# Turning the routing weights of four token tiles in one transpose, and the routed bias as one product

## What was changed

The weights of all four tiles are turned by one transpose: `wts` read as 128 tokens x 32 (tile, expert) gives 32 partitions x 128 tokens. The biases lie in SBUF as a matrix of 32 rows and four blocks of 128 columns: block j holds the biases in rows 8j to 8j+7 and zeros elsewhere. One product of 32 rows and 512 columns gives the bias of all four tiles. GpSimd fills the matrix with zeros at the start, and four transfers in place of one bring the biases in after that.

```diff
-        b2_s = sb("b2_s", [NE, D])
-        wtsT = sb("wtsT", [NE, T])
+        b2_s = sb("b2_s", [TT * NE, TT, D])
+        wtsT = sb("wtsT", [TT * NE, P])
@@ SyncE
             sp.dma_start(X[:], x.rearrange(by_tile, p=P)).then_inc(x_in, 16)
-            sp.dma_start(b2_s[:], b2).then_inc(b2_in, 16)
+            sp.wait_ge(b2_blank, 1)
+            for j in range(TT):
+                sp.dma_start(b2_s[j * NE:(j + 1) * NE, j, :], b2).then_inc(b2_in, 16)
@@ GpSimd
             pool.memset(K[:, 2, 0:1], 1.0).then_inc(fills, 1)
+            pool.memset(b2_s[:], 0.0).then_inc(b2_blank, 1)
@@ ScalarE
                 if e == AFTER_WEIGHTS:
                     act.wait_ge(wtsT_ready, 1)
-                    act.activation(wtsT[:], bank[0:NE, MISC, :], ACT.Identity, scale=ALPHA).then_inc(wtsT_done, 1)
+                    act.activation(wtsT[:], bank[0:TT * NE, MISC, 0:P], ACT.Identity, scale=ALPHA).then_inc(wtsT_done, 1)
@@ TensorE
                 if e == AFTER_WEIGHTS:
                     pe.wait_ge(wts_done, 1)
-                    for j in range(TT):
-                        last = pe.transpose(bank[0:NE, MISC, j * P:(j + 1) * P], wts[:, j, :], ident)
-                    last.then_inc(wtsT_ready, 1)
+                    pe.transpose(bank[0:TT * NE, MISC, 0:P], wts[:].rearrange("p t e -> p (t e)"),
+                                 ident).then_inc(wtsT_ready, 1)
                 if e == AFTER_BIAS:
-                    pe.wait_ge(b2_in, 16)
+                    pe.wait_ge(b2_in, 16 * TT)
                     pe.wait_ge(wtsT_done, 1)
-                    for j in range(TT):
-                        last = pe.matmul(bank[:, MISC, j * D:(j + 1) * D], wtsT[:, j * P:(j + 1) * P], b2_s[:],
-                                         start=True, stop=True)
-                    last.then_inc(bias_done, 1)
+                    pe.matmul(bank[:, MISC, :], wtsT[:], b2_s[:].rearrange("p t d -> p (t d)"),
+                              start=True, stop=True).then_inc(bias_done, 1)
```

More of the change, by code:

```diff
@@ L179, in build @@
         b2_in = sem("b2_in")
+        b2_blank = sem("b2_blank")
         w1_in = [sem(f"w1_in{e}") for e in range(NE // 2)]
```

## What the kernel has to compute

```python
def _moe(t, gate_w, gate_b, mlp1_w, mlp1_b, mlp2_w, mlp2_b):
    logits = t @ gate_w + gate_b
    top_v, top_i = jax.lax.top_k(logits, K)            # K = 2 of E = 8
    probs = jax.nn.softmax(top_v, axis=-1)
    w = jnp.zeros((T, E), t.dtype).at[jnp.arange(T)[:, None], top_i].set(probs)
    def body(acc, ew):
        w1, b1, w2, b2, we = ew
        h = _swiglu(t @ w1 + b1)
        y = h @ w2 + b2
        return (acc + we[:, None] * y, None)
```

## Where the time went without the edit

| | before |
|---|---|
| median of 3 runs (lowest to highest) | 77.57 us (77.52 to 77.84) |
| the profiled execution, its own time | 77.54 us |
| span of its slowest core | 75.8 us |
| TensorE busy | 65.8 us (87%) |
| VectorE busy | 59.1 us (78%) |
| ScalarE busy | 42.8 us (57%) |
| GpSimd busy | 12.3 us (16%) |
| routing-weight transposes, line 1068 | 4 products, 43.9 to 44.5 us of the span |
| routed bias, line 1074 | 4 products (8 records), 47.2 to 48.4 us of the span |

### One profiled run, no edit

One profiled execution on the slowest core, in us unless ns is written; L12 is line 12 of the kernel. 1 busy time (PEld: TensorE's weight loads), 2 busy tenths in 40 slices (PEclk: granted clock), 3 DMA queues, 4 the chain that ended last, 5 costly groups with the idle time before them and its releaser, 6 DMA issues.

```text
span 75.8 us, 1305 instructions; the slowest of 8 cores (74.9 to 75.8 us)
## 1 busy us (share of the span) xinstructions
PE 65.8 (87%) x426; PEld 47.4 (63%) x426; DVE 59.1 (78%) x227; ACT 42.8 (57%) x75; POOL 12.3 (16%) x28
## 2 busy tenths in 40 slices
PE   3996699798883999799999999999999999999600
PEld 1332473635123524599888876888779999999500
DVE  4087398999997898572999999844998997899860
ACT  6107789947695032688799999399994000030120
POOL 3039700000020347000740000000000000030140
PEclk9999999999999559999999999999999999999999
DMA  0957999996000000000000000000000000000202
GB/s 2 252 34 242 385 292 288 231 318 227 2 0 0 0 0 0 0 0 4 9 0 0 0 0 0 0 0 0 4 0 0 0 9 0 0 0 5 64 0 69
DMA packets 2406, 4.62 MB, mean 61 GB/s; under 512 B 216, under 2 KB 1504, under 8 KB 2272
## 3 DMA queue, kind: packets, MB, share of 16 engines
q1 hardware_dynamic: 2400, 4.54, 21.3%
HBM read 4.28 MB, written 0.26 MB: 60 GB/s over the span
## 4 chain that ended last, share of the span: by engine, by line
PE 62%; DVE 20%; ACT 4%; DMA 4%; issue 3%; POOL 2%; POOLq 1%
PE bank L1024 18%; PE bank L1000 11%; PE bank L1005 10%; PE bank L1001 10%; PE bank L881 4%; DMA XL<-in_x 4%; PE bank L949 3%; ACT L427 2%; PE bank L1074 1%; DVE q L635 1%; PE bank L959 1%; DVE q L637 1%; DVE st L522 1%; PE bank L1058 1%; DVE p L603 1%
## 5 line engine op out<-in xcount | busy, mean ns | idle before, releaser
L881 PE MATMUL bank<-idle 128*128 128x512 bf16 x48 | 13.6, 434 | 1.7 <-DVE idle L549 1.2
L1024 PEld LDWEIGHTS bank<-w_s,lin 128*128 128x128 f32 x128 | 14.4, 192 | 0.1
L1024 PE MATMUL bank<-w_s,lin 128*128 128x128 f32 x128 | 14.5, 275 | 0.0
L1000 PE MATMUL bank<-tT_hi,w_hi 128*128 128x512 f32 (+1 forms) x34 | 13.3, 393 | 0.4 <-ACT tT_hi L467 0.4
L1001 PE MATMUL bank<-tT_hi,w_lo 128*128 128x512 f32 (+1 forms) x34 | 12.9, 382 | 0.0
L1005 PE MATMUL bank<-tT_lo,w_hi 128*128 128x512 f32 (+1 forms) x34 | 12.7, 383 | 0.0
L484 ACT ACTIVATE glu<-bank,b1g 128x512 f32<-128x512 f32 x16 | 10.9, 689 | 2.4 <-PE bank L1005 2.3
L881 PEld LDWEIGHTS bank<-idle 128*128 128x128 bf16 x48 | 4.9, 111 | 10.0 <-issue 3.8
L478 ACT ACTIVATE lin<-bank,b1l 128x512 f32<-128x512 f32 x16 | 10.9, 689 | 0.2
L803 DVE SCALAR_TENSOR_TENSOR acc<-bank,wts,acc 128x128 f32<-128x128 f32 x32 | 9.9, 346 | 1.1
L788 DVE SCALAR_TENSOR_TENSOR lin<-glu,lin 128x1024 f32<-128x1024 f32 (+1 forms) x9 | 9.9, 1105 | 0.8
(11 more groups left out here) (141 smaller groups left out, 83.6 us busy)
## 6 DMA issues: line engine op xcount, KB each, us to landing
w_s<-in_w SPq DMA_DIRECT2D x4, 512.0 KB, 9.4
w_s<-in_w SPq DMA_DIRECT2D x1, 1024.0 KB, 13.5
third_s<-in_third SPq DMA_DIRECT2D x1, 364.0 KB, 6.3
XL<-in_x SPq DMA_DIRECT2D x1, 256.0 KB, 3.2
X<-in_x SPq DMA_DIRECT2D x1, 256.0 KB, 13.4
second_s<-in_second SPq DMA_DIRECT2D x1, 128.0 KB, 4.4
out<-fin SPq DMA_DIRECT2D x1, 128.0 KB, 1.8
out<-fin SPq DMA_DIRECT2D x2, 64.0 KB, 1.6
```

Source lines behind the costliest of these rows:

```text
L881: pe.matmul(bank[:, to, :], idle[:, 0:P], idle[:], start=True, stop=True)
L1000: pe.matmul(dst, w1_hi[:, e, c], tT_hi[:, t], start=True, stop=False)
L1024: return pe.matmul(to, hid[:, e, h, j * P:(j + 1) * P], w2_s[:, e, h * D:(h + 1) * D], start=(h == 0), stop=(h == HB - 1))
```

## Expected

TensorE was taken to set the pace, with ScalarE behind it. Transposes 0.33 us less plus bias products 0.2 us less gave 0.53 us less, 77.57 to about 77.05 us, range 76.8 to 77.4 us.

## Measured

New time over old: 0.9968, so close to no change.

The changed kernel took 77.26 us (median of 21 runs, 77.08 to 77.77), the kernel before 77.52 us in the same series. The ratio is 0.9968, with a 95% interval from 0.9956 to 0.9981; it leaves out the executions in which the cores of a die ran longer at a lower granted clock, as happens now and then with either kernel. That is 0.25 us less (0.15 to 0.34), about half of the 0.52 us that the prediction set between 77.57 and 77.05 us.

What follows compares the result with a forecast made beforehand.

Steps and rivals of the forecast that it cites:

- What bounds: Where the change acts: TensorE sets the pace without pause, ScalarE follows, idle 1.29 us behind the bias products.
- The transposes: On TensorE's chain: four pieces of 0.11 us, 0.44 us in all, become one; 0.33 us less.
- The bias products: On TensorE's chain: eight passes, 1.08 us, become two passes of 512 columns, 0.88 us; 0.2 us less.
- by columns: Wide bias product: a 512-column pass takes four times 0.107 to 0.112 us, 0.43 to 0.45 us, 0.88 us for both.
- The first-layer product behind the bias: On TensorE's chain: takes 0.43 us instead of 0.23, a restart taken as staying.
- GpSimd's blanking of the bias matrix: Near 1.2 us of the span, before GpSimd has other work: about 0.7 us, three times as wide as K's memset.
- ScalarE's copy of the turned weights: ScalarE's eviction, 0.57 us for 512 columns: shrinks, off the chain.
- the forecast's strongest way to a slower kernel: Wide product at half the granted clock: two passes about 2 us, time 78.1 us; slower by over 0.5% 0.04.

## Afterwards

### Why the prediction was right or wrong

The main cause of the measured outcome is the transposes. One in place of four takes 0.11 us of TensorE's path instead of 0.44, in a stretch in which TensorE alone sets the pace. The wide bias product gave 0.03 us. With four transposes put back into the changed kernel, and nothing else, it took 77.44 us, a ratio of 0.9996 (0.9977 to 1.0015) to the kernel before; with the one transpose kept and the wide bias product cut into four, it took 77.15 us, a ratio of 0.9959 (0.9941 to 0.9978). The two differ by 0.29 us, and their twelve runs each do not cross. The whole change measured 0.9968 (0.9956 to 0.9981).

The forecast was 77.05 us, range 76.8 to 77.4 us, from 0.33 us less at the transposes and 0.2 us less at the bias product. The measured 77.26 us lies in the range because the range left room for a term to miss, not because the sum was right: the larger chance, 0.68, was on more than 0.5% less, and 0.3% less was measured.

- What bounds: the forecast had TensorE in one stream set the pace, with ScalarE behind it. Right. ScalarE still waited 1.26 us for it behind the bias product, and a wide bias product issued twice lengthened the path by its full 0.86 us.
- The transposes: 0.33 us less was forecast, 0.33 us was measured. Right.
- The bias products: 0.2 us less was forecast (1.08 to 0.88 us), 0.03 us less was measured (1.08 to 1.05 us, on all eight cores). This is the step that failed. The forecast divided 1.08 us by eight passes, got 0.135 us, and took the distance to the second layer's 0.112 us as a cost of each pass that a wide product escapes. It is a cost paid once: 0.19 us for a first weight load that does not run under the product ahead (an exposed load). The rest is columns, 1024 in either form; the wide bias product issued twice cost 1.91 us, 0.86 for the second. So "by columns" was the right rate for the two passes, 0.86 us, and the entry had to be added to it.
- The first-layer product behind the bias, which takes 0.43 us instead of the usual 0.23: forecast to stay, and it stayed, 0.44 us. But it was noted without its cause, which is the same as that of the entry. Asking why the product behind takes 0.2 us longer would have pointed to the 0.2 us in front. With the bias product padded with zeros from 32 to 128 rows both exposed loads went: 0.86 and 0.23 us, and the kernel took 76.74 us, a ratio of 0.9909 (0.9873 to 0.9944).
- Off the path: GpSimd's blanking of the bias matrix took 0.52 us at 1.15 us of the span (0.7 was forecast, as three times the 0.24 us of a memset a third as wide), ScalarE's copy of the turned weights 0.25 us instead of 0.57. Neither shows on the path, as forecast.
- The clock: the forecast's strongest way to a slower kernel was a wide product at half the granted clock. It did not happen. From 43 to 50 us of the span the granted clock was 1.00 (the 2.4 GHz level) in every microsecond, and its two passes took 0.86 us behind the entry.

The path of TensorE got 0.33 + 0.03 = 0.36 us shorter, and the times fell by 0.25 us (0.15 to 0.34). The trace of each core shows the 0.36 us: from the first product of the first layer to the last instruction the slowest core took 42.17 us before and 41.81 us after. That the time fell a little less is not explained; what one execution of each shows is that the slowest core came to that first product at 31.63 us before and 31.71 us after. Within one execution the start of the bias products differs by almost 0.9 us between cores before the change (46.39 to 47.28 us) and by 1.1 us after (45.93 to 47.02), from work ahead of the change, and the time is that of the slowest of eight.

### What to carry to other kernels

Fewer, wider products save passes only where a pass costs more than its columns; count the columns on both sides first, and compare a group's time over its number of passes with care, since a stall on entry looks like a slow pass. Look at the first weight load of a group: if it starts only when the product ahead is through, find out what differs, here the number of rows. In this kernel a small product in the middle of a stream of 128-row products was cheaper with 128 rows and zeros than with 32: 0.4 us less, in two exposed loads. With 8 rows it had the same two (1.08 and 0.43 us).

### What the runs showed of the hardware that was not expected

A float32 weight load of 8 or 32 rows did not run under the 128-row product ahead of it, nor a 128-row load under the last pass of such a product: this cost 0.19 us on entry and 0.2 us on exit. Among themselves the passes of few rows overlapped their loads (eight of 128 columns at 0.11 us each after the first). The transposes, whose weights have 128 rows and only 8 or 32 columns, cost neither: the one transpose's load starts 0.23 us behind the one ahead (43.71 and 43.48 us), and the product behind it takes 0.23 us. So it is the number of rows that counts here, not of columns, and not whether the row count is 8 or 32. Row counts between 32 and 128 were not run, and why a load of another row count is held back is open.
